# Negated scores with a running minimum, and a repacked value and output-weight layout in the second attention layer

## What was changed

Scores are kept negated: the VectorE instruction that adds the adjacency has `scale=-1.0`, which negates the sum, and takes the row's minimum, which goes straight into `neg_max`; the exponential has `scale=-1.0` too. The instruction on `row_max` is gone, and ScalarE waits for `s_read`. In layer 1 the columns of the value weight and its bias, and the rows of the output weight, are put on the host in the order: first 32 of each of 8 heads, then last 16 of each. The values are stored as eight blocks of 32 and, for the tails, as blocks of 32 columns that hold 16 values and 16 zeros. `attend` makes eight products of 32 rows, and four pairs that accumulate head j's tail and head j+4's into 32 rows. The contraction of `output` has three chunks; `w_o1` isn't zeroed, and its weight is loaded in one piece by one DMA.

```diff
-        self.dhp = 32 if self.dh == 32 else 64
-        self.oc = heads * self.dhp // P
-        self.hpc = P // self.dhp
+        self.oc = D // P
...
+        v_tail = [v[:, g, 2 * P:4 * P].rearrange("p (j d) -> p j d", j=HB) for g in range(G)]
...
-        pieces["O1a"] = (stage[:, 1, 0:2, :], None, w_o1[:, :, 0:2, :], 1.0)
-        pieces["O1b"] = (stage[:, 0, 0:2, :], None, w_o1[:, :, 2:4, :], 1.0)
+        pieces["O1"] = (whole(1), chunks(o1), w_o1[:, :, 0:DC, :], 1.0)
...
-                 "O1a": (wo_zeroed, 1),
+                 "O1": (j_ready, last_use("V", 1)),
...
@@ attend
-                    r, c = (h % L.hpc) * L.dhp, h // L.hpc
-                    mm = pe.matmul(o_bank[r:r + L.dhp, c * P:(c + 1) * P], L.v[g][:, h, :], pT[:, h, :],
+                    r, c = (h % HB) * 32, h // HB
+                    mm = pe.matmul(o_bank[r:r + 32, c * P:(c + 1) * P], v[:, g, h * 32:(h + 1) * 32], pT[:, h, :],
                                    start=True, stop=True)
+                if L is layer1:
+                    for a in range(2):
+                        for j in range(HB):
+                            mm = pe.matmul(o_bank[j * 32:(j + 1) * 32, 2 * P:3 * P], v_tail[g][:, j, a * 32:(a + 1) * 32],
+                                           pT[:, a * HB + j, :], start=a == 0, stop=a == 1)
...
@@ exp
-                    act.wait_ge(neg_max_ready, banks_before(n) + h // HB + 1)
+                    act.wait_ge(s_read, banks_before(n) + h // HB + 1)
-                op = act.activation(probs[:, n % 2, h, :], scores[:, h, :], ACT.Exp,
+                op = act.activation(probs[:, n % 2, h, :], scores[:, h, :], ACT.Exp, scale=-1.0,
...
@@ evacuate, values
+                    if L is layer0:
+                        op = dve.tensor_tensor(v[:, i, 0:D], src[:, 0:D], L.bv[:, :], ALU.add)
+                    else:
+                        dve.tensor_tensor(v[:, i, 0:2 * P], src[:, 0:2 * P], L.bv[:, 0:2 * P], ALU.add)
+                        for a in range(2):
+                            op = dve.tensor_tensor(v_tail[i][:, :, a * 48:a * 48 + 16],
+                                                   src[:, 2 * P:D].rearrange("p (j a d) -> p j a d", a=2, d=16)[:, :, a, :],
+                                                   L.bv[:, 2 * P:D].rearrange("p (j a d) -> p j a d", a=2, d=16)[:, :, a, :], ALU.add)
...
@@ add_adjacency
-                                                  in1=adj[:, n % N, :], scale=1.0, scalar=LOWEST, op0=ALU.add,
-                                                  op1=ALU.max, accum_out=row_max[:, n % 2, h:h + 1])
+                                                  in1=adj[:, n % N, :], scale=-1.0, scalar=HIGHEST, op0=ALU.add,
+                                                  op1=ALU.min, accum_out=neg_max[:, n % 2, h:h + 1])
                     if h % HB == HB - 1:
                         op.then_inc(s_read, 1)
-                        dve.wait_ge(s_read, banks_before(n) + q + 1)
-                        dve.tensor_scalar(neg_max[:, n % 2, q * HB:(q + 1) * HB], row_max[:, n % 2, q * HB:(q + 1) * HB],
-                                          -1.0, None, ALU.mult).then_inc(neg_max_ready, 1)
...
@@ GpSimd, before step 5
-                    pool.memset(w_o1[:, :, :, :].rearrange("p s c n -> p (s c n)").bitcast(F32), 0.0).then_inc(wo_zeroed, 1)
```

More of the change, by code:

```diff
@@ L37 @@
 PARTS = [(HIGH, HIGH), (HIGH, LOW), (LOW, HIGH)]
-LOWEST = -3.4028234663852886e38
+HIGHEST = 3.4028234663852886e38
 LN_EPS = 1e-5
@@ L158, in build @@
         w_slot = sb("w_slot", [P, 5, 2, DC, D], F32R)
-        w_o1 = sb("w_o1", [P, 2, layer1.oc, D], F32R)
+        w_o1 = sb("w_o1", [P, 2, 4, D], F32R)
         stage = sb("stage", [P, 2, DC, D])
@@ L168, in build @@
         v = sb("v", [P, G, 4 * P])
-        for L in layers:
-            L.v = [v[:, g, 0:L.heads * L.dhp].rearrange("p (h d) -> p h d", h=L.heads) for g in range(G)]
+        v_tail = [v[:, g, 2 * P:4 * P].rearrange("p (j d) -> p j d", j=HB) for g in range(G)]
         pT = sb("pT", [P, 12, P])
@@ L174, in build @@
         xb = sb("xb", [P, 2, D])
-        row_max = sb("row_max", [P, 2, 12])
         neg_max = sb("neg_max", [P, 2, 12])
@@ L213, in build @@
         blk_zeroed = sem("blk_zeroed")
-        wo_zeroed = sem("wo_zeroed")
         x_loaded = [sem(f"x_loaded{i}") for i in range(GROUPS)]
@@ L230, in build @@
         s_read = sem("s_read")
-        neg_max_ready = sem("neg_max_ready")
         abs_done = sem("abs_done")
@@ L296, in build @@
         pieces["V1"] = (whole(0), chunks(v1), w_slot[:, 1], 1.0)
-        pieces["O1a"] = (stage[:, 1, 0:2, :], None, w_o1[:, :, 0:2, :], 1.0)
-        pieces["O1b"] = (stage[:, 0, 0:2, :], None, w_o1[:, :, 2:4, :], 1.0)
+        pieces["O1"] = (whole(1), chunks(o1), w_o1[:, :, 0:DC, :], 1.0)
         w1_slot = [w_slot[:, s] for s in (2, 3, 4, 0)]
         for i in range(4):
-            pieces[f"w1{i}"] = (whole((1 + i) % 2), chunks(w1)[:, :, i * PIECE * P:(i + 1) * PIECE * P], w1_slot[i], 1.0)
-        w2_pieces = [("w20", 0, 3, 1, w_slot[:, 1]), ("w23", 7, 2, 0, w2_extra[:, :, :, :]), ("w21", 3, 3, 1, w_o1[:, :, 0:3, :]),
-                     ("w22", 6, 1, 0, w_o1[:, :, 3:4, :]), ("w24", 9, 3, 0, xT[:, :, :, 0:D]), ("w25", 9, 3, 1, w_slot[:, 2])]
+            pieces[f"w1{i}"] = (whole(i % 2), chunks(w1)[:, :, i * PIECE * P:(i + 1) * PIECE * P], w1_slot[i], 1.0)
+        w2_pieces = [("w20", 0, 3, 0, w_slot[:, 1]), ("w23", 7, 2, 1, w2_extra[:, :, :, :]), ("w21", 3, 3, 0, w_o1[:, :, 0:3, :]),
+                     ("w22", 6, 1, 1, w_o1[:, :, 3:4, :]), ("w24", 9, 3, 1, xT[:, :, :, 0:D]), ("w25", 9, 3, 0, w_slot[:, 2])]
         w2_at = [{}, {}]
@@ L315, in build @@
         W2_LATE = ["w21", "w22", "w24", "w25"]
-        HEADS_OF = {"O1a": range(0, 4), "O1b": range(4, 8)}
-        STAGED_BEFORE = {"V0": "K02", "O0": "Q02", "K1": "V0", "Q1": "O0", "V1": "K1", "O1a": "Q1", "O1b": "V1",
-                         "w10": "O1a", "w11": "O1b", "w12": "w10", "w13": "w11", "w20": "w12", "w23": "w13",
+        STAGED_BEFORE = {"V0": "K02", "O0": "Q02", "K1": "V0", "Q1": "O0", "V1": "K1", "O1": "Q1",
+                         "w10": "V1", "w11": "O1", "w12": "w10", "w13": "w11", "w20": "w12", "w23": "w13",
                          "w21": "w20", "w22": "w23", "w24": "w22", "w25": "w21"}
@@ L330, in build @@
                  "w22": (op_ready, STEPS), "w24": (f_ready, FC), "w25": (f_ready, FC + PIECE)}
-        LOAD_AT = {1: ["K1"], 2: ["Q1"], 3: ["V1"], 4: ["O1a"], 5: ["O1b"], 6: ["w10"], 7: ["w11"], 9: ["w12"],
+        LOAD_AT = {1: ["K1"], 2: ["Q1"], 3: ["V1"], 4: ["O1"], 6: ["w10"], 7: ["w11"], 9: ["w12"],
                    10: ["w13"], 11: ["w20"], 12: ["w23"], 14: ["w21"], 15: ["w22"]}
-        SPLIT_AT = {2: ["K1"], 3: ["Q1"], 4: ["V1"], 5: ["O1a"], 6: ["O1b"], 7: ["w10"], 9: ["w11"], 10: ["w12"],
+        SPLIT_AT = {2: ["K1"], 3: ["Q1"], 4: ["V1"], 5: ["O1"], 7: ["w10"], 9: ["w11"], 10: ["w12"],
                     11: ["w13"], 13: ["w20"], 14: ["w23"]}
@@ L336, in build @@
         PROJ_NO = [{"K": W_NO["K02"], "Q": W_NO["Q02"], "V": W_NO["V0"], "O": W_NO["O0"]},
-                   {"K": W_NO["K1"], "Q": W_NO["Q1"], "V": W_NO["V1"], "O": W_NO["O1b"]}]
+                   {"K": W_NO["K1"], "Q": W_NO["Q1"], "V": W_NO["V1"], "O": W_NO["O1"]}]
         w_o = [w_slot[:, PROJ_W[0]["O"]], w_o1[:, :, :, :]]
@@ L360, in load_w @@
                         sp.wait_ge(w_low, W_NO[before])
[L361 to L367, removed]
+                sp.dma_start(staged, src).then_inc(w_loaded[name], 16)
             def load_vector(name, src, which):
@@ L673, in high_w @@
                 staged, _, dst, scale = pieces[name]
-                act.wait_ge(w_loaded[name], 16 * len(HEADS_OF.get(name, [0])))
+                act.wait_ge(w_loaded[name], 16)
                 if name in FREED:
                     act.wait_ge(*FREED[name])
[L677 to L682, removed]
+                act.activation(dst[:, HIGH], staged, ACT.Copy, scale=scale).then_inc(w_high, 1)
             def high_tokens(t, c):
@@ L856, in low_w @@
                 dve.wait_ge(w_high, W_NO[name])
[L857 to L864, removed]
+                dve.scalar_tensor_tensor(out=dst[:, LOW], in0=staged, scalar=scale, in1=dst[:, HIGH].bitcast(F32),
+                                         op0=ALU.mult, op1=ALU.subtract).then_inc(w_low, 1)
             def low_tokens(t, c):
@@ L877, in evacuate @@
                     if ph == GROUPS:
-                        dve.memset(L.v[i][:, :, L.dh:L.dhp], 0.0).then_inc(v_padded, 1)
-                    op = dve.tensor_tensor(L.v[i][:, :, 0:L.dh], src[:, 0:D].rearrange("p (h d) -> p h d", h=L.heads),
-                                           L.bv[:, :].rearrange("p (h d) -> p h d", h=L.heads), ALU.add)
+                        dve.memset(v_tail[i][:, :, 16:48], 0.0).then_inc(v_padded, 1)
+                    if L is layer0:
[6 more added lines that the diff above has]
```

(21 more changed lines are left out.)

## What the kernel has to compute

```python
# layer 0, then LayerNorm of x + result
q, k = (x @ Wq.T), (x @ Wk.T); v = x @ Wv.T + bv           # 12 heads of 32
a = einsum('bnhd,bmhd->bhnm', q, k) * SCALE + adj[:, None]
pad_mask = all(a == 0, axis=-1)                            # such rows give zeros
o = einsum('bhnm,bmhd->bnhd', softmax(a), v).reshape(B, N, 384)
x = layernorm(x + o @ Wo.T + bo)

# layer 1, then LayerNorm of x + result
scores = einsum('bhqd,bhkd->bhqk', q, k) * 48 ** -0.5 + adj[:, None]   # 8 heads of 48
ctx = einsum('bhij,bhjd->bhid', softmax(scores), v).reshape(b, n, 384)
h = rmsnorm(x + ctx @ wo + bo) * alpha1 + gamma1
h = rmsnorm(h + silu(h @ w1 + b1) @ w2 + b2) * alpha2 + gamma2
x = layernorm(x + h)
```

## The kernel as it stood

| engine | busy us | share of the span |
|---|---|---|
| PE | 287.8 | 92% |
| DVE | 215.4 | 69% |
| ACT | 167.4 | 54% |
| POOL | 157.7 | 51% |

### Profiler output for the unedited kernel

How to read it: one execution, slowest core, us unless ns; L and a number is a source line. 1 busy time by engine, 2 the same in 40 slices (tenths; PEclk the granted TensorE clock), 3 DMA queues, 4 the chain that set the end, 5 groups by cost and what they waited for, 6 DMA issues and landing times.

```text
span 311.3 us, 5627 instructions; the slowest of 8 cores (306.8 to 311.3 us)
## 1 busy us (share of the span) xinstructions
PE 287.8 (92%) x1742; PEld 253.3 (81%) x1742; DVE 215.4 (69%) x651; ACT 167.4 (54%) x493; POOL 157.7 (51%) x182
## 2 busy tenths in 40 slices
PE   5996979998989898999999999999999999999990
PEld 4875858877877677998889988888899998789990
DVE  4567759769999989777566695533957556733674
ACT  3445665778763967674847658647940027660000
POOL 7000315627786675673545989563893243401341
PEclk9997989999999997999999999999999999999997
DMA  6999773642520144352153473205040201100001
GB/s 166 251 151 258 157 119 35 158 122 52 155 65 0 35 101 105 83 151 79 51 148 102 84 135 18 69 10 126 15 140 27 77 27 26 51 0 2 26 27 51
DMA packets 31150, 26.87 MB, mean 86 GB/s; under 512 B 5264, under 2 KB 30352, under 8 KB 31120
## 3 DMA queue, kind: packets, MB, share of 16 engines
q1 hardware_dynamic: 31120, 26.50, 36.2%
HBM read 17.05 MB, written 3.15 MB: 65 GB/s over the span
## 4 chain that ended last, share of the span: by engine, by line
PE 57%; ACT 6%; DVE 5%; issue 3%; POOL 2%; POOLq 0%; ACTq 0%
PE bank L610 16%; PE bank L590 16%; PE bank L559 6%; PE bank L521 5%; PE bank L489 4%; PE bank L486 4%; ACT probs L712 3%; PE bank L549 3%; DVE neg_max L910 3%; PE bank L535 2%; ACT pT L724 1%; PE bank L570 1%; DVE scores L904 1%; ACT w_slot L681 1%; POOL probs L1115 1%
## 5 line engine op out<-in xcount | busy, mean ns | idle before, releaser
L712 ACT ACTIVATE probs<-scores,neg_max 128x128 f32<-128x128 f32 x160 | 62.2, 395 | 35.6 <-DVE neg_max L910 33.9
L1115 POOL TENSOR_TENSOR probs<-probs,weight 128x512 f32<-128x512 f32 x40 | 40.6, 1040 | 51.9 <-DVE weight L927 49.7
L590 PE MATMUL bank<-xT,w_slot 128*128 128x512 f32 x216 | 51.3, 393 | 0.1
L590 PEld LDWEIGHTS bank<-xT,w_slot 128*128 128x128 f32 x216 | 40.0, 188 | 9.0 <-issue 1.0
L904 DVE CUSTOM_DVE_ANT_0 scores<-bank,adj 128x128 f32<-128x128 f32 x160 | 42.8, 451 | 1.8 <-PE bank L521 1.4
L521 PE MATMUL bank<-gT 128*128 128x512 f32 (+2 forms) x168 | 37.9, 376 | 4.5 <-DMA gT<-gT 3.5
L521 PEld LDWEIGHTS bank<-gT 128*128 128x128 f32 x168 | 29.1, 204 | 10.0 <-DMA gT<-gT 3.8
L489 PE MATMUL bank<-xT,w_slot 128*128 128x512 f32 x135 | 32.5, 392 | 0.0
L712 ACT ACTIVATION_READ_ACCUMULATOR probs<-scores,neg_max 128x1 f32 x160 | 30.9, 193 | 0.0
L489 PEld LDWEIGHTS bank<-xT,w_slot 128*128 128x128 f32 x135 | 25.1, 188 | 5.0
L961 DVE TENSOR_TENSOR gT<-bank,gT 128x512 fp32r<-128x512 f32 x24 | 16.0, 686 | 16.2 <-ACT gT L764 16.0
(11 more groups left out here) (107 smaller groups left out, 578.8 us busy)
## 6 DMA issues: line engine op xcount, KB each, us to landing
stage<-in_L_gnn_w_dram SPq DMA_DIRECT2D x8, 576.0 KB, 5.5
gT<-gT SPq DMA_DIRECT2D x32, 96.0 KB, 3.2
gT<-gT SPq DMA_DIRECT2D x48, 48.0 KB, 2.1
x_nat<-in_x_dram SPq DMA_DIRECT2D x2, 768.0 KB, 8.0
x<-x_nat SPq DMA_DIRECT2D x8, 192.0 KB, 4.6
v<-x SPq DMA_DIRECT2D x8, 192.0 KB, 3.4
out_dram<-xb SPq DMA_DIRECT2D x8, 192.0 KB, 1.9
probs<-in_x_turned_dram SPq DMA_DIRECT2D x3, 256.0 KB, 5.0
```

Source lines behind the costliest of these rows:

```text
L590: mm = pe.matmul(j_bank[:, k % JB, :], w[:, a, c, (m % PIECE) * P:(m % PIECE + 1) * P], xT[:, b, c, :], start=i == 0, stop=i == len(todo) - 1)
L712: op = act.activation(probs[:, n % 2, h, :], scores[:, h, :], ACT.Exp, bias=neg_max[:, n % 2, h:h + 1], accum_out=row_sum[:, n % 2, h:h + 1])
L1115: pool.tensor_tensor(probs[:, n % 2, hs, :], probs[:, n % 2, hs, :], weight[:, n % 2, hs].unsqueeze(2).to_broadcast([P, HB, P]), ALU.mult) ...
```

## Forecast, written ahead of the run

From 118 us the chain was taken as almost all TensorE, before that VectorE and ScalarE feeding it. Terms 3.5 + 3 + 0.5 + 0.5 = 7.5 us took 316.05 to 308.5 us, 8 in 10 between 304.5 and 312.0 us.

## Timing with the edit

Change in run time: -3.3%.

The changed kernel takes 304.74 us (median of 4 runs, 303.92 to 305.04; a fifth took 306.85), beside 315.96 us of the kernel before (median of 4): 11.2 us less by the medians. The ratio is 0.967, 95% interval 0.960 to 0.973, which is 8.5 to 12.6 us. The profiled execution took 304.91 us, the span of its slowest core (core 2) is 303.1 us. VectorE's busy time fell from 215.4 to 191.6 us, TensorE's only from 287.8 to 286.2 us.

A forecast was written before the change was run, and what follows sets the result against it.

The forecast's parts named there:

- Second layer, 3.5 us from a contraction of three chunks in place of four: Second layer: `output` falls from 2.10 to 1.57 us a step, `attend` stays about equal; 3.5 us less in sum.
- That one step would give nothing: Second layer: of 8 steps saving 0.5 us each, one lies beside moments and GpSimd, where it only becomes idle time.
- The stall would go with the instruction: First layer: the 5.50 us negating instruction beside GpSimd's memsets goes; TensorE regains only its waits, 3 us.
- Thirty-eight other small instructions gone: The other negating instructions, 0.2 us each: without them ScalarE waits less in steps that it bounds, 0.5 us.
- TensorE's clock, low after the waits near 119 us: TensorE's clock near 119 us may give back 1 us more; half, 0.5 us, was counted in the sum.
- The rival: Second layer's `attend`: accumulating pairs don't overlap, 1.6 us more a step, 12.7 us in all, 321 us; slower given 0.03.

## Review

### Why the prediction was right in its direction and short in its size

**The main cause of the measured outcome, 11.2 us less (315.96 to 304.74 us), is a stall of VectorE that went away.** For every bank of four heads VectorE made minus the row maximum with a tensor-scalar instruction on 128 x 4 elements. One of them took 5.50 us instead of 0.17 and ended with the second of two GpSimd memsets of 2.67 us in a row; another took 2.71 us and ended with a third. Rows of the kernel before, on its slowest core:

```profile
92.13 1.00 POOL L1108 TENSOR_TENSOR xb<-x_nat,bo_b 128x384 f32<-128x384 f32 x1
...
95.68 2.66 POOL L1092 MEMSET gT<- 128x3072 f32 x1
...
110.20 2.71 DVE L910 TENSOR_SCALAR neg_max<-row_max 128x4 f32<-128x4 f32 x1
...
110.21 2.67 POOL L1092 MEMSET gT<- 128x3072 f32 x1
```

All eight cores show both, 5.50 to 5.53 us and 2.70 to 2.72 us. With the same multiplication in tensor-tensor form, all memsets in place, it took 0.16 to 0.17 us beside a memset, and the stretch from the scores of step 6 to those of step 8 fell from 29.6 to 24.8 us, just as in the changed kernel; this kernel took 306.06 us where the one before took 312.32 us on that chip. The stall was worth 4.7 us in that stretch, and on two of the eight cores, the slowest among them, 1.5 us more behind it, where TensorE had waited and then ran at a lower granted clock. The next largest part is the second layer's smaller contraction, 3.7 us.

The Trainium skill has a rule that fits this ("SBUF — State Buffer", section "Who interferes with whom"): a tensor-scalar instruction of VectorE can enter a two-port mode, in which it contends with GpSimd for a port pair that is held for a whole instruction, while one with two SBUF inputs contends only with a GpSimd instruction that reads SBUF. The traces agree on the memsets, which only write: 5.50 us for the first form, 0.16 us for the second. For the second form beside GpSimd's arithmetic, which reads, they show a longest of 1.05 us, which ended with the GpSimd instruction. That the small instruction of the kernel before ran in the two-port mode is an inference; no trace shows the mode.

Point by point:

- *Second layer, 3.5 us from a contraction of three chunks in place of four, with `attend` unchanged in length.* Right: `output` went from 2.10 to 1.57 us a step, `attend` from 1.02 to 1.01 us. Steps 10 to 14 gave 2.2 us and the stretch after step 15 gave 1.5 us (with a memset put back and nothing else changed), 3.7 us in sum. Two kernels on one chip that differ by this layout and the loads of its weight took 304.93 and 301.23 us, 3.7 us apart. That one step would give nothing, since the chain leaves TensorE for the moments and GpSimd there, was right too: from step 14's scores to step 15's it is 10.4 us in both kernels.
- *The stall would go with the instruction, and TensorE would get back only its own waits, 3 us.* The mechanism was right, the term was too small: it was 4.7 us. The sum took TensorE's listed waits for the turned probabilities and the scores and the slow `attend` beside them, and left out the wait of 1.07 us in front of step 8's scores, which the profile puts down to "issue"; I had supposed that block loads stood there and would hide a part. The issue of those loads had ended at 109.9 us, and the scores began at 119.32 us, right after VectorE had split the last queries (117.81 us, 1.41 us long), work that stood behind both stalls. With the stalls gone that wait went as well: the changed kernel's trace lists no idle time in front of step 8's scores.
- *Thirty-eight other small instructions gone would give 0.5 us, by shortening ScalarE's wait.* The mechanism shows, the term was too small: 1.4 us came from steps 4 to 6. In the first of these two steps of the kernel before, on core 0, one of the small instructions took 0.77 us and ended with a GpSimd multiplication, and ScalarE waited 1.21 us; without the instruction (the scores negated and nothing else) ScalarE waits 0.41 us, and the step is 0.8 us shorter. In the second, one took 0.47 us in the same way; ScalarE's wait fell from 1.65 to 1.34 us and the step by 0.6 us. The prediction's 0.2 us for each had left out those that last until a GpSimd instruction ends: besides the two stalled ones, 12 of the 40 on core 0 took over 0.25 us. In tensor-tensor form they do this too, and cost the same 1.4 us.
- *TensorE's clock, low after the waits near 119 us, would give back 1 us, of which the sum took half.* It gave back 1.5 us where it had been low. On core 0 of the kernel before TensorE had waited 0.94 and 1.07 us just ahead, and from 119.5 to 123.0 us its granted clock was 0.5, the level of 1.2 GHz; on core 1 it stayed at 1.00, the level of 2.4 GHz (TensorE's timelines of core 0 and of core 1, the scores of step 8):

```profile
119.32 3.34 PE L521 MATMUL bank<-gT 128*128 128x384 f32 x12 [1.07 <-issue]
```

```profile
119.76 1.99 PE L521 MATMUL bank<-gT 128*128 128x384 f32 x12 [1.07 <-issue]
```

  From step 8's scores to step 10's this made 20.1 to 20.2 us on cores 0 and 2 and 18.6 us on the other six. None of the 32 cores of the four kernels without the stall shows it (18.6 to 18.7 us). With the memset of the output weight gone but the instruction kept, five of eight cores still had it.
- *Nothing was said of the clock at the end of the kernel.* In the profiled execution of the changed kernel the granted clock of the slowest core was 0.81 from 206.8 to 223.0 us and from 248.8 to 262.0 us, neither the level of 1.2 nor that of 2.4 GHz, though TensorE was busy without a gap; the kernel before had 1.00 there. Beside the 109.9 us of the changed kernel with a memset put back, on the second chip, this took 1.7 us from four cores and 3.3 us from the others. Whether the change or the chip brought it isn't shown. The time came out 0.2 us above the lower end of the predicted range. Without this loss, which the prediction didn't have, it would by these numbers have come out below the range (an estimate), so that it lies inside is partly luck.
- *The rival, that accumulating pairs don't overlap over the four row groups and cost 12.7 us.* It didn't come: 16 records took 0.44 us.

Found are 4.7 + 1.4 + 3.7 = 9.8 us, and 1.5 us of the clock at step 8 where a core had been at the low level: 11.3 us. The four kernels of the second chip agree with these terms: 7.4 us measured for the negated scores alone (4.7 + 1.4 + 1.5 = 7.6), 6.3 us for the other form (4.7 + 1.5 = 6.2), 7.2 us for the changed kernel with the instruction kept (3.3 + 3.7 = 7.0, without the clock's 1.5), 11.1 us for the changed kernel with the memset put back (11.3). That the kernel before had the low clock at step 8 on that chip too is assumed; it has no trace there. On the first chip the slowest cores of the two profiled executions are 8.2 us apart (311.3 and 303.1 us): 0.3 us up to step 4's scores, 1.4, 4.7, 1.5 and 2.2 us, less the 1.8 us by which the last stretch was longer. The 11.2 us of the medians are 3 us more than that; these 3 us lie in runs without a trace, since the profiled execution of the kernel before took only 313.04 us, and they aren't assigned to anything.

### What to carry to other kernels

Look in the profile for one instruction whose longest is far above its median (here 170 ns and 5503 ns) and see whether its end coincides with the end of an instruction on GpSimd: exchanging its form, or folding it into a neighbour, is then worth far more than its median suggests, and the work of GpSimd need not be touched. When a stall goes, count all that is late behind it on the stalled engine, waits that the profile calls "issue" and matmuls at a low clock behind them included. And sum small instructions by the times that they took, not by their median, and look at who waited for them.

### What the runs showed of the hardware that had not been expected

- Two VectorE instructions that do the same multiplication on 128 x 4 elements behave differently beside a GpSimd memset of 2.67 us: the tensor-scalar form lasts until the memset ends (2.91 us with one memset, 5.50 us with two in a row), the tensor-tensor form takes 0.16 us. This held on all eight cores. With the first form the memset behind the first one also began before VectorE got its turn.
- The stalled tensor-scalar instruction started before GpSimd's memset did by the profile (92.86 and 93.07 us, 92.55 and 92.77 us), but in both a GpSimd addition of 1.0 us was already running, and the memset followed on it without a gap. The tensor-tensor form in that place ended with the addition (0.31 us long); the tensor-scalar form went on to the end of the last memset.
- Beside GpSimd's additions and multiplications, 1.0 us long, both forms often last until one of these ends (0.30 to 1.07 us in place of 0.17 us).
- Thirty-two matmul records of 32 rows take TensorE as long as sixteen of 64 rows (1.01 and 1.02 us), pairs that accumulate into the same 32 rows among them.
